# A graph network with a three-expert attention block: high and low fp32r parts for scores and averages, expert results through memory, and the output projection inside the experts' stage

## The chip, the cores and the metric

The kernel runs on one core of one Trainium2 chip. The metric is the device time of one execution in microseconds (us). Before the change it is 1388.28 us, the median of three runs (1385.33 to 1389.57).

## What is computed

Two parts follow each other: two layers of graph attention over 1250 nodes and 40000 edges (not touched here), and on their result `x` (1250 x 768, padded to 1280) a block of three attention "experts":

```python
qk = norm(x) @ Wqk + bqk                 # q and k, three experts of 256 channels
for e in range(3):
    qe, ke, ve = q[:, e], k[:, e], norm(x) @ Wv[e] + bv[e]
    if e == 0: qe = conv3(qe)            # three taps along the tokens
    att = softmax(causal(qe @ ke.T / 16))
    ys.append(att @ ve)
combined = concat(ys * gate_weight)      # top 2 of 3, by token and expert
out = x + combined @ Wp + bp
```

The causal mask leaves out later tokens, so a block of 128 tokens needs scores against itself and the blocks ahead of it.

## The kernel before

Tokens are ten blocks of 128 (`NB`). TensorE multiplies fp32 operands in two ways here. An fp32 product is one `matmul` that the trace shows as two records with a weight load each. An fp32r product is three matmuls (`split_products`): high by high, high by low, low by high part, where the high part is the value rounded to fp32r and the low part is the rest.

`turn_tokens` (L1406) normalizes x2, turns it and writes its parts `xnT`; it uses the buffer of `y` for x2. Then `run_experts` (L1596) is one block of engine programs with a loop over three experts. In each expert TensorE runs:

- four projections, q and k by two halves of 128 channels (L1682, fp32r, 54 matmuls each), alternately into the three banks `ps_a` and `ps_b`;
- `value(b)` (L1692, fp32r, 18 matmuls of 256 columns) into the only buffer `ps_v`;
- `score(i)` (L1705, fp32) into `ps_a`, `turn(i)` (L1713, transposes of `prob` into `ps_b`), `average(i)` (L1722, fp32) into `ps_y`.

The order is written out: value(0), score(0), value(1), then for i = 1 to 9 turn(i-1), score(i), for i up to 4 value(2i), average(i-1), value(2i+1), and last turn(9), average(9). ScalarE takes the projections out of their banks (with the taps' first product for q, L1762), then per block the exponential (L1771) and the copy of the turned block to `prob_T` (L1776); behind blocks 5, 6 and 7 it takes the high part of the next weights (L1386), whose low part is POOL's (L1391). VectorE adds the other two taps (L1794), biases the values (L1804), masks, takes the maximum and negates it (`softmax_max`, L1812 to L1817), and scales the average by the gate's share over the sum (`take`, L1822 to L1827) into `y`, which stays in SBUF. SP loads the next expert's weights, after the last expert those of the projection.

`project_out` (L1847) is a block of its own: POOL copies a block of `y` to `yt` (its place in a loop must be fixed, L1881), TensorE turns it (L1892), ScalarE and VectorE take high and low part (L1917, L1936), TensorE multiplies by `Wp` (L1902, 54 fp32r matmuls of 256 columns a block), VectorE adds bias and x (L1943, L1946), SP loads x (L1874), ScalarE's queue stores (L1921). Turning is one block ahead of multiplying.

Of the kernel before, what the change touches and what calls it, by code (L numbers as in the profile page):

```python
# [1595 lines left out]
def run_experts(nc, xnT, wqk, bqk, wv, bv, conv_w, conv_b, w_out, w, buffers, gate, share, ident, y):  # L1596


# [6 lines left out]
    with ExitStack() as ctx:  # L1605
# [5 lines left out]
        raw = sb("raw_q", [P, CT, NODES + 2], FP32)  # L1611
        qT, kT = sb("qT", [P, CT, NPAD], FP32), sb("kT", [P, CT, NPAD], FP32)
        v = sb("v", [P, NB, HD], FP32)
        future = sb("future", [P, P], FP32)
        prob = [sb(f"prob{u}", [P, NPAD], FP32) for u in (0, 1)]
        prob_T = [sb(f"prob_T{u}", [P, NB, P], FP32) for u in (0, 1)]
# [4 lines left out]
        ps_a, ps_b = ps("ps_scores", [P, 3 * BANK]), ps("ps_turned", [P, 3 * BANK])  # L1621
        ps_y, ps_v = ps("ps_y", [P, BANK]), ps("ps_v", [P, BANK])
        gate_shifted, gate_exp_ready, gate_order = sem("gate_shifted"), sem("gate_exp_ready"), sem("gate_order")
        thirds = ThirdsOfWeights(sem, "next", buffers, w)
        (loaded, consts, projected, a_free, b_free, y_free, q_raw, q_tap, order, tap_order, q_ready, k_ready, v_ready,
         scored, masked, max_ready, prob_ready, turned, summed, taken, values_done, v_free, v_projected) = (
            sem(n + "_x") for n in (
                "loaded", "consts", "projected", "a_free", "b_free", "y_free", "q_raw", "q_tap",
                "order", "tap_order", "q_ready", "k_ready", "v_ready", "scored", "masked", "max_ready", "prob_ready",
                "turned", "summed", "taken", "values_done", "v_free", "v_projected"))  # L1630
# [15 lines left out]
        @block.gpsimd  # L1646
        def _(pool):
            pool.memset(taps[:, 1:EXPERTS, :, 0:1], 0.0)
            pool.memset(taps[:, 1:EXPERTS, :, 1:2], 1.0)
            pool.memset(taps[:, 1:EXPERTS, :, 2:3], 0.0)  # L1650
            pool.memset(tap_bias[:, 1:EXPERTS, :], 0.0)
            pool.memset(raw[:, :, 0:1], 0.0)
            pool.memset(raw[:, :, NODES + 1:NODES + 2], 0.0)
            pool.memset(qT[:, :, NODES:NPAD], 0.0)
            pool.memset(future[:, :], 0.0).then_inc(consts, 1)
            pool.wait_ge(consts, 1)

            pool.affine_select(out=future[:, :], in_=future[:, :], compare_op=ALU.is_ge, fill=ABSENT, base=0,
                               pattern=[[-1, P]], channel_multiplier=1).then_inc(consts, 1)
            with pool.Fori(0, EXPERTS) as e:  # L1660
                thirds.low(pool, e)

        @block.tensor
        def _(pe):
            pe.sem_inc(y_free, 1)
            pe.sem_inc(v_free, 1)
            with pe.Fori(0, EXPERTS) as e:

                pe.wait_ge(thirds.split, e * 3 + 2)
                for i in range(2 * CT):  # L1670
# [5 lines left out]
                    else:  # L1676
                        pe.wait_ge(b_free, e * (NB + CT) + i // 2 + 1)
                    for n in range(0, NPAD, BANK):
# [8 lines left out]
                def value(b):  # L1687

                    pe.wait_ge(v_free, e * NB + b + 1)
                    for k in range(KT):  # L1690
                        for j, (left, right) in enumerate(split_products(xnT, w)):
                            last = pe.matmul(ps_v[:, 0:HD], left[:, k, b * P:(b + 1) * P], right[:, 2, k, :],  # L1692
# [6 lines left out]
                def score(i):  # L1699

                    pe.wait_ge(a_free, e * (NB + CT) + CT + i + 1)
                    for n in range(0, (i + 1) * P, BANK):
                        wide = min(BANK, (i + 1) * P - n)
                        for c in range(CT):
                            last = pe.matmul(ps_a[:, n:n + wide], qT[:, c, i * P:(i + 1) * P], kT[:, c, n:n + wide],  # L1705
                                             start=(c == 0), stop=(c == CT - 1))
                    last.then_inc(scored, 1)

                def turn(i):
                    pe.wait_ge(prob_ready, e * NB + i + 1)  # L1710
                    pe.wait_ge(b_free, e * (NB + CT) + CT + i + 1)
                    for s in range(i + 1):
                        last = pe.transpose(ps_b[:, s * P:(s + 1) * P], prob[i % 2][:, s * P:(s + 1) * P], ident[:, :])  # L1713
                    last.then_inc(turned, 1)

                def average(i):
# [27 lines left out]
        def _(act):  # L1744
            act.sem_inc(a_free, 1)
            act.sem_inc(b_free, 1)
            for i in (0, 1):
# [4 lines left out]
            with act.Fori(0, EXPERTS) as e:  # L1752
                for i in range(2 * CT):
                    g, c = divmod(i, CT)
                    of, free = ((ps_a, a_free), (ps_b, b_free))[i % 2]
                    bias = qk_bias[:, g, bass.ds(e, 1), c:c + 1].rearrange("p e c -> p (e c)")
                    act.wait_ge(projected, e * MINE + i + 1)
                    if g == 0:
                        act.activation(raw[:, c, 1:NODES + 1], of[:, 0:NODES], ACT.Identity, bias=bias).then_inc(free, 1)
                        act.wait_ge(free, e * (NB + CT) + 2)  # L1760

                        act.activation(qT[:, c, 0:NODES], raw[:, c, 0:NODES], ACT.Identity,  # L1762
                                       scale=taps[:, bass.ds(e, 1), c, 0:1].rearrange("p e t -> p (e t)"),
                                       bias=tap_bias[:, bass.ds(e, 1), c:c + 1].rearrange("p e c -> p (e c)")
                                       ).then_inc(q_tap, 1)
                    else:
                        act.activation(kT[:, c, :], of[:, 0:NPAD], ACT.Identity, bias=bias).then_inc(free, 1)
                for i in range(NB):
                    wide = (i + 1) * P
                    act.wait_ge(max_ready, e * NB + i + 1)  # L1770
                    act.activation(prob[i % 2][:, 0:wide], ps_a[:, 0:wide], ACT.Exp, scale=SCALE,  # L1771
                                   bias=cols[i % 2][:, 1:2], accum_out=cols[i % 2][:, 2:3]).then_inc(prob_ready, 1)
                    act.wait_ge(prob_ready, e * NB + i + 1)
                    act.sem_inc(a_free, 1)
                    act.wait_ge(turned, e * NB + i + 1)
                    act.activation(prob_T[i % 2][:, 0:i + 1, :], ps_b[:, 0:wide].rearrange("p (s t) -> p s t", t=P),  # L1776
                                   ACT.Copy).then_inc(b_free, 1)
                    if i in NEXT_WEIGHTS:
# [3 lines left out]
                        thirds.high(act, e, NEXT_WEIGHTS.index(i))  # L1782

        @block.vector
        def _(dve):
# [3 lines left out]
            with dve.Fori(0, EXPERTS) as e:  # L1789
                for c in range(CT):  # L1790

                    dve.wait_ge(q_tap, e * CT + c + 1)
                    for t in (1, 2):
                        last = dve.scalar_tensor_tensor(  # L1794
                            out=qT[:, c, 0:NODES], in0=raw[:, c, t:t + NODES],
                            scalar=taps[:, bass.ds(e, 1), c, t:t + 1].rearrange("p e t -> p (e t)"),
                            in1=qT[:, c, 0:NODES], op0=ALU.mult, op1=ALU.add)
                        last.then_inc(tap_order, 1)
                        dve.wait_ge(tap_order, e * 2 * CT + 2 * c + t)
                    dve.sem_inc(q_ready, 1)  # L1800

                def take_value(b):
                    dve.wait_ge(v_projected, e * NB + b + 1)
                    dve.tensor_tensor(v[:, b, :], ps_v[:, 0:HD],  # L1804
                                      v_bias[:, bass.ds(e, 1), :].rearrange("p e c -> p (e c)"), ALU.add).then_inc(v_ready, 1)
# [12 lines left out]

                def take(i):
# [7 lines left out]
                    dve.tensor_scalar(y[:, i, bass.ds(e * HD, HD)], ps_y[:, 0:HD], c[:, 3:4], None,  # L1827
                                      ALU.mult).then_inc(taken, 1)
# [5 lines left out]
                take_value(0)  # L1834
                softmax_max(0)
                take_value(1)
                for i in range(1, NB):
                    softmax_max(i)
                    if 2 * i < NB:
                        take_value(2 * i)  # L1840
                    take(i - 1)
                    if 2 * i < NB:
                        take_value(2 * i + 1)
# [3 lines left out]
def project_out(nc, y, w, bias, x, ident, out):  # L1847

    with ExitStack() as ctx:
        sb, ps, sem = scope(nc, ctx)  # L1850
        bias_row = sb("out_bias", [P, C_IN], FP32)
        yt = [sb(f"yt{u}", [P, C_IN], FP32) for u in (0, 1)]
        yT = [[sb(f"yT{part}{u}", [P, KT, P], FP32R) for part in (0, 1)] for u in (0, 1)]
        xt = [sb(f"xt_o{u}", [P, C_IN], FP32) for u in (0, 1)]
        out_t = [sb(f"out_t{u}", [P, C_IN], FP32) for u in (0, 1)]
        ps_t, ps_o = ps("ps_t_o", [P, 2 * BANK]), [ps(f"ps_o_o{u}", [P, 2 * BANK]) for u in (0, 1)]
        loaded, y_ready, turned, high_moved, moved, product, taken, out_ready = (
            sem(n + "_o") for n in ("loaded", "y_ready", "turned", "high_moved", "moved", "product", "taken",
                                    "out_ready"))
        x_in, stored = ([sem(f"{n}_o{u}") for u in (0, 1)] for n in ("x_in", "stored"))  # L1860
        block = ctx.enter_context(nc.Block())

        def rows_of(dram, b):
            return dram[bass.ds(b, 1), :, :].rearrange("b p c -> (b p) c")

        @block.sync
        def _(sp):
            sp.dma_start(bias_row[:, :], bias.partition_broadcast(P)).then_inc(loaded, 16)
            for u in (0, 1):
                sp.sem_inc(stored[u], 16)  # L1870
            for b, u, _ in blocks_by_two(sp):

                sp.wait_ge(out_ready, b + 1)
                sp.dma_start(xt[u][:, :], rows_of(x, b)).then_inc(x_in[u], 16)  # L1874

        @block.gpsimd
        def _(pool):
# [213 lines left out]
```

## Time and profile before

| | |
|---|---|
| median of three runs | 1388.28 us |
| the profiled execution's own time | 1391.34 us |
| its span in the trace | 1389.7 us |
| TensorE busy, share of the span | 85% |
| VectorE, ScalarE, POOL | 58%, 40%, 15% |
| first projection of the first expert starts | 937.6 us |
| last average of the third expert ends | 1303.0 us |
| last output product ends | 1383.9 us |

The shares are means over stages with different limits; the stages touched here lie behind 935 us. PE is TensorE's matmul side, PEld its weight loads, which overlap with matmuls; DVE is VectorE, ACT ScalarE. A matmul's duration in a row holds its way through the array, so the spacing of starts tells what a stream of them costs.

### The profile page before, as it was taken

To read this page: it belongs to the slowest core of one execution; us is meant where nothing else is said; L and a number is where in the kernel's file an instruction comes from. 1 tells how busy PE (TensorE), PEld (TensorE's weight loads), DVE (VectorE), ACT (ScalarE), POOL (GpSimd) and SP (SyncE) were. 2 spreads that over 40 slices of the span, in tenths; PEclk is the share of its full clock that TensorE was granted. 3 is DMA by queue.
4 is the path that set the end of the run, shared out by engine and by line. 5 is a ranking of instruction groups with operands and counts; after the bars stand their busy time and mean duration, and the time that the engine had idled before them with its cause. 6 is when DMAs were issued, how large, how long until landed. Compare 5 with 4: busy or idle time off the path is not lost. (4 is left out here: it accounts for less than half of the span.)

```text
span 1389.7 us, 17910 instructions
## 1 busy us (share of the span) xinstructions
PE 1180.2 (85%) x6229; PEld 971.3 (70%) x6229; DVE 800.8 (58%) x1742; ACT 550.4 (40%) x1017; POOL 211.0 (15%) x275
## 2 busy tenths in 40 slices
PE   2799999839999745999971999179999999999798
PEld 1466678628887534888861888158867886886698
DVE  7998979967799994322226698642232232123143
ACT  4887752228887732110115564241132123113110
POOL 5444522000000000211100000340020002002010
PEclk9899999959999987999985999579999999999899
DMA  4411112336123236222114022511001002000032
GB/s 142 148 60 52 58 43 84 155 103 228 53 76 99 80 106 212 87 76 75 46 55 136 26 87 69 192 44 52 1 24 46 0 0 68 0 0 23 35 110 94
DMA packets 49231, 105.85 MB, mean 76 GB/s; under 512 B 6139, under 2 KB 23135, under 8 KB 49166
## 3 DMA queue, kind: packets, MB, share of 16 engines
q1 hardware_dynamic: 44542, 90.39, 19.7%
q10 hardware_dynamic: 3456, 9.70, 1.9%
q0 software_dynamic: 1168, 4.95, 1.2%
q8 instruction: 34, 0.56, 0.2%
q14 instruction: 31, 0.25, 0.1%
HBM read 74.15 MB, written 30.87 MB: 76 GB/s over the span
## 5 line engine op out<-in xcount | busy, mean ns | idle before, releaser
L1361 PE MATMUL sums<-xl,weight 128*128 128x257 f32 x800 | 182.8, 387 | 26.9 <-DVE weight L1219 26.7
L1361 PEld LDWEIGHTS sums<-xl,weight 128*128 128x128 f32 x800 | 151.2, 192 | 58.3 <-DVE weight L1219 37.8
L1301 ACT ACTIVATE steep<-level_t,src_col 128x256 f32<-128x256 f32 (+1 forms) x170 | 102.4, 602 | 36.2 <-DVE weight L1212 22.3
L1212 DVE TENSOR_TENSOR weight<-steep,weight 128x256 f32<-128x256 f32 (+1 forms) x170 | 92.2, 542 | 31.0 <-ACT weight L1305 30.7
L1361 PE MATMUL sums<-xl_high,weight 128*128 128x512 f32 (+1 forms) x400 | 101.4, 345 | 9.9 <-DVE weight L1227 9.9
L1305 ACT ACTIVATE weight<-level_t,src_col 128x256 f32<-128x256 f32 (+1 forms) x170 | 102.3, 602 | 13.4 <-PE sums L1361 13.4
L1219 DVE SCALAR_TENSOR_TENSOR weight<-weight,table 128x256 f32<-128x256 f32 (+1 forms) x170 | 92.4, 543 | 0.0
L1391 POOL TENSOR_TENSOR w_expert_low<-w_raw,w_expert_high 128x1536 fp32r<-128x1536 f32 x12 | 41.2, 3440 | 321.7 <-ACT w_expert_high L1386 321.7
L728 PE MATMUL banks<-weight_high,xT 128*128 128x512 f32 x240 | 87.6, 418 | 1.4 <-DVE xT L393 1.4
L728 PE MATMUL banks<-skips_high,xT 128*128 128x512 f32 x240 | 86.5, 413 | 0.0
L966 PE MATMUL ps_w_p<-weight_high,xT_p 128*128 128x512 f32 (+1 forms) x320 | 81.6, 343 | 3.1 <-PE ps_t_p L950 2.4
L1361 PEld LDWEIGHTS sums<-xl_high,weight 128*128 128x128 f32 x400 | 70.3, 193 | 19.5 <-DVE weight L1227 10.2
L430 DVE TENSOR_SCALAR key_hot<-key_ids,key 128x360 bf16<-128x360 f16 x316 | 83.0, 323 | 0.3 <-DVE key L530 0.3
L682 PE MATMUL banks<-key_hot,lane_hot 128*128 128x360 bf16 x320 | 66.4, 333 | 17.4 <-ACT lane_hot L619 10.1
L966 PE MATMUL ps_s_p<-skips_high,xT_p 128*128 128x512 f32 (+1 forms) x320 | 79.9, 337 | 0.0
L1722 PE MATMUL ps_y<-v,prob_T 128*128 128x256 f32 x330 | 76.4, 380 | 4.0 <-ACT prob_T L1776 4.0
L615 ACT ACTIVATE distance<-lane_ids,minus_lane 128x128 bf16<-128x128 f16 x237 | 77.1, 388 | 5.9 <-PE banks L682 5.9
L1705 PE MATMUL ps_scores<-kT,qT 128*128 128x512 f32 (+3 forms) x216 | 76.0, 492 | 0.0
L1722 PEld LDWEIGHTS ps_y<-v,prob_T 128*128 128x128 f32 x330 | 61.3, 190 | 14.2 <-ACT prob_T L1776 4.7
L1203 POOL TENSOR_TENSOR stats<-stats,eps_half 128x1 f32<-128x1 f32 x20 | 8.0, 400 | 414.2 <-DVE stats L1251 414.2
L1361 PE MATMUL sums<-xl_low,weight 128*128 128x512 f32 x200 | 68.9, 344 | 0.0
L1902 PE MATMUL ps_o_o<-w_expert_high,yT 128*128 128x256 f32 x360 | 68.5, 289 | 0.0
(252 smaller groups left out, 2640.7 us busy)
## 6 DMA issues: line engine op xcount, KB each, us to landing
xl_rows<-xl_t SPq DMA_DIRECT2D x10, 514.0 KB, 3.4
xl<-xl_rows SPq DMA_DIRECT2D x4, 1285.0 KB, 9.4
skip<-out_p SPq DMA_DIRECT2D x10, 512.0 KB, 2.9
skip_t<-skip SPq DMA_DIRECT2D x10, 512.0 KB, 4.3
h<-h SPq DMA_DIRECT2D x10, 512.0 KB, 2.9
xt_p<-h SPq DMA_DIRECT2D x10, 512.0 KB, 4.7
w_raw<-in_L_ffn_Wqk SPq DMA_DIRECT2D x6, 768.0 KB, 6.6
level_t<-levels SPq DMA_DIRECT2D x16, 256.0 KB, 4.2
```

The lines of the kernel that those rows point to most:

```text
L430: last = dve.tensor_scalar(key_hot[:, u, j, :], key_ids[:, :], key[:, g * GROUP + j:g * GROUP + j + 1], None, ALU.is_equal)
L615: last = act.activation(distance[:, u, j, :], lane_ids[:, :], ACT.Square, bias=minus_lane[:, g * GROUP + j:g * GROUP + j + 1])
L728: last = pe.matmul(to[:, at:at + BANK], left[:, k, :], right[:, k, at:at + BANK], start=(k == 0 and i == 0), stop=(k == KT - 1 and i == le ...
L966: last = pe.matmul(to[:, n:n + wide], left[:, k, :], right[:, k, n:n + wide], start=(k == 0 and i == 0), stop=(k == kt - 1 and i == len(pa ...
L1212: dve.tensor_tensor(weight[n % WEIGHTS][:, 0:wide], steep[n % STEEP][:, 0:wide], weight[n % WEIGHTS][:, 0:wide], ALU.max).then_inc(larger_ ...
L1219: dve.scalar_tensor_tensor(out=weight[n % WEIGHTS][:, 0:wide], in0=weight[n % WEIGHTS][:, 0:wide], scalar=1.0, in1=table[:, s, first * P:f ...
L1301: act.activation(steep[n % STEEP][:, 0:wide], level[u][:, 0, 0:wide], ACT.Exp, bias=src_col[:, s, head, 0:1])
L1305: act.activation(weight[n % WEIGHTS][:, 0:wide], level[u][:, 1, 0:wide], ACT.Exp, bias=src_col[:, s, head, 1:2]).then_inc(exp_ready, 1)
L1361: last = pe.matmul(sums[r % 2][:, k, bank, 0:columns], of[:, k * P:(k + 1) * P], right, start=(s == 0 and i == 0), stop=(s == NB - 1 and i ...
L1705: last = pe.matmul(ps_a[:, n:n + wide], qT[:, c, i * P:(i + 1) * P], kT[:, c, n:n + wide], start=(c == 0), stop=(c == CT - 1))
L1722: last = pe.matmul(ps_y[:, 0:HD], prob_T[i % 2][:, s, :], v[:, s, :], start=(s == 0), stop=(s == i))
L1902: last = pe.matmul(ps_o[u][:, g * HD:(g + 1) * HD], left[:, k, :], right[:, g, k, :], start=(k == 0 and i == 0), stop=(k == KT - 1 and i = ...
```

## The change

Scores and averages become fp32r products: q, k, v and the turned probabilities each get a high part (ScalarE) and a low part (VectorE). The values are biased in their bank first and have two buffers, the second in the third bank of `ps_a`; value(1) moves ahead of score(0). Edges and padding are cleared by VectorE in each expert, as `raw` now shares its place with `prob`, and the sum of the taps, `q`, with `prob_T`. Each scaled average goes to a small tile `y_t` and from there by ScalarE's queue to memory (`y_rows`), and SP loads it again by blocks. The output projection has no block of its own: each engine goes on to it behind its loop, written out without loops and in the banks of the experts (its turning, high and low parts, products and closing sums are the steps of before); POOL's copies are gone, SP issues all its loads and stores. Cut to what matters:

```diff
@@ run_experts: banks @@
+        banks = ps("banks_x", [P, 8 * BANK])
+        ps_a, ps_b, ps_y = banks[:, 0:3 * BANK], banks[:, 3 * BANK:6 * BANK], banks[:, 6 * BANK:7 * BANK]
+        ps_v = [banks[:, 7 * BANK:7 * BANK + HD], banks[:, 2 * BANK:2 * BANK + HD]]
@@ run_experts: tensor @@
-                            last = pe.matmul(ps_a[:, n:n + wide], qT[:, c, i * P:(i + 1) * P], kT[:, c, n:n + wide],
-                                             start=(c == 0), stop=(c == CT - 1))
+                            for j, (left, right) in enumerate(split_products(qT, kT)):
+                                last = pe.matmul(ps_a[:, n:n + wide], left[:, c, i * P:(i + 1) * P], right[:, c, n:n + wide],
+                                                 start=(c == 0 and j == 0), stop=(c == CT - 1 and j == 2))
...
-                        last = pe.matmul(ps_y[:, 0:HD], prob_T[i % 2][:, s, :], v[:, s, :],
-                                         start=(s == 0), stop=(s == i))
+                        for j, (left, right) in enumerate(split_products(prob_T[i % 2], v)):
+                            last = pe.matmul(ps_y[:, 0:HD], left[:, s, :], right[:, s, :],
+                                             start=(s == 0 and j == 0), stop=(s == i and j == 2))
...
                 value(0)
+                value(1)
                 pe.wait_ge(q_ready, (e + 1) * CT)
-                pe.wait_ge(b_free, e * (NB + CT) + CT + 1)
+                pe.wait_ge(k_ready, (e + 1) * CT)
                 score(0)
-                value(1)
@@ run_experts: scalar @@
+                high_q(0)
+                high_k(0)
+                high_q(1)
+                high_k(1)
...
+                def store(i):
+                    act.wait_ge(taken, e * NB + i + 1)
+                    act.dma_start(y_rows[i, :, bass.ds(e * HD, HD)], y_t[i % 2][:, :]).then_inc(y_out[i % 2], 16)
+                high_value(0)
+                high_value(1)
+                exponential(0)
+                for i in range(1, NB):
+                    high_prob(i - 1)
+                    exponential(i)
+                    if 2 * i < NB:
+                        high_value(2 * i)
+                        high_value(2 * i + 1)
+                    if i >= 2:
+                        store(i - 2)
                     if i in NEXT_WEIGHTS:
...
                         thirds.high(act, e, NEXT_WEIGHTS.index(i))
+                high_prob(NB - 1)
+                store(NB - 2)
+                store(NB - 1)
@@ run_experts: vector @@
+                def low_k(c):
+                    dve.scalar_tensor_tensor(out=kT[1][:, c, :], in0=of[:, 0:NPAD],
+                                             scalar=qk_bias[:, 1, bass.ds(e, 1), c:c + 1].rearrange("p e c -> p (e c)"),
+                                             in1=kT[0][:, c, :], op0=ALU.add, op1=ALU.subtract).then_inc(k_ready, 1)
...
+                def low_prob(i):
+                    dve.wait_ge(prob_high, e * NB + i + 1)
+                    dve.tensor_tensor(prob_T[i % 2][1][:, 0:i + 1, :], ps_b[:, 0:(i + 1) * P].rearrange("p (s t) -> p s t", t=P),
+                                      prob_T[i % 2][0][:, 0:i + 1, :], ALU.subtract).then_inc(b_free, 1)
...
+                    dve.wait_ge(y_out[i % 2], e * (16 * NB // 2) + 16 * (i // 2) + 16)
+                    dve.tensor_scalar(y_t[i % 2][:, :], ps_y[:, 0:HD], c[:, 3:4], None, ALU.mult).then_inc(taken, 1)
...
-                take_value(0)
+                sum_taps(0)
+                low_q(0)
+                sum_taps(1)
+                low_k(0)
+                low_q(1)
+                low_k(1)
+                bias_value(0)
+                low_value(0)
+                bias_value(1)
+                low_value(1)
                 softmax_max(0)
-                take_value(1)
                 for i in range(1, NB):
+                    low_prob(i - 1)
                     softmax_max(i)
...
+                low_prob(NB - 1)
                 take(NB - 1)
 @@ the projection, behind the loops: sync and tensor @@
+            def load_y(b):
+                sp.wait_ge(y_out[b % 2], 16 * ((EXPERTS - 1) * (NB // 2) + b // 2 + 2))
+                if b >= 2:
+                    sp.wait_ge(out_turned, b - 1)
+                sp.dma_start(yt[b % 2][:, :], y_rows[b, :, :]).then_inc(yt_in[b % 2], 16)
+            def load_x(b):
+                if b >= 2:
+                    sp.wait_ge(out_ready, b - 1)
+                sp.dma_start(xt[b % 2][:, :], x[b, :, :]).then_inc(xt_in[b % 2], 16)
+            sp.wait_ge(values_done, EXPERTS)
+            sp.dma_start(bias_row[:, :], b_out.partition_broadcast(P)).then_inc(bias_in, 16)
+            for b in (0, 1):
+                load_y(b)
+                load_x(b)
+            for b in range(NB):
+                if b + 2 < NB:
+                    load_y(b + 2)
+                sp.wait_ge(out_ready, b + 1)
+                sp.dma_start(out[b, :, :], out_t[b % 2][:, :]).then_inc(out_left[b % 2], 16)
+                if b + 2 < NB:
+                    load_x(b + 2)
...
+            pe.wait_ge(a_free, EXPERTS * (NB + CT) + 1)
+            transposes(0)
+            thirds.wait(pe, EXPERTS - 1)
+            for b in range(NB):
+                if b + 1 < NB:
+                    transposes(b + 1)
+                products(b)
```

## Rows read from the trace of the kernel before

**Rows 1.** Stages: window, its length, busy time (and count) by engine, granted clock, DMA share, GB/s.

```profile
1223.50:1303.00 79.50, 76.75 (x419) 60.34 (x417) 24.96 (x67) 22.39 (x34) 10.29 (x3) 1.00 0.03 10
1312.00:1316.00 4.00, 4.00 (x21) 4.00 (x21) 0.96 (x1) 0.81 (x1) 0.83 (x1) 0.51 0.00 0
```

**Rows 2.** Timeline, third expert: start, us, engine, line, operation; score(9) and average(8) in fp32.

```profile
1287.69 4.46 PE L1705 MATMUL ps_scores<-kT,qT 128*128 128x512 f32 x12
1291.99 4.05 PE L1722 MATMUL ps_y<-v,prob_T 128*128 128x256 f32 x18
```

**Rows 3.** Timeline, third expert's projection: first of 36, first of 15 and next fp32r matmuls.

```profile
1202.81 0.40 PE L1682 MATMUL ps_scores<-xnT_high,w_expert_high 128*128 128x512 f32 x1
1204.20 0.19 PEld L1682 LDWEIGHTS ps_scores<-xnT_low,w_expert_high 128*128 128x128 f32 x1
...
1210.99 0.28 PE L1682 MATMUL ps_scores<-xnT_high,w_expert_high 128*128 128x256 f32 x1
...
1212.79 0.28 PE L1682 MATMUL ps_scores<-xnT_high,w_expert_high 128*128 128x256 f32 x1
```

**Rows 4.** Timeline, third expert: turn(4), the next weights, average(5), turn(6).

```profile
1258.23 0.74 PE L1713 MATMUL ps_turned<-ident,prob 128*128 128x128 f32 x5 [0.30 <-PE ps_v L1692]
...
1265.76 1.48 ACT L1386 ACTIVATE w_expert_high<-w_raw 128x1536 fp32r<-128x1536 f32 x1
...
1267.87 2.75 PE L1722 MATMUL ps_y<-v,prob_T 128*128 128x256 f32 x12
...
1270.87 0.99 PE L1713 MATMUL ps_turned<-ident,prob 128*128 128x128 f32 x7 [0.25 <-ACT prob L1771]
```

**Rows 5.** Chain that ended last, in order of time: the output projection's start.

```profile
1312.41 8.07 PE ps_o_o L1902 x54
1320.48 0.66 PE ps_t_o L1892 x6
1321.13 6.47 PE ps_o_o L1902 x54
```

**Rows 6.** Timeline, end of the third expert, with TensorE's idle time ahead in brackets.

```profile
1292.53 1.49 DVE L1815 TENSOR_REDUCE softmax<-ps_scores 128x1 f32<-128x1280 f32 x1
...
1295.88 1.25 PE L1713 MATMUL ps_turned<-ident,prob 128*128 128x128 f32 x10
...
1297.17 1.24 ACT L1776 ACTIVATE prob_T<-ps_turned 128x1280 f32<-128x1280 f32 x1 [1.51 <-PE ps_turned L1713]
1298.46 4.58 PE L1722 MATMUL ps_y<-v,prob_T 128*128 128x256 f32 x20 [1.33 <-ACT prob_T L1776]
...
1303.69 0.48 DVE L1827 TENSOR_SCALAR y<-ps_y,softmax 128x256 f32 x1 [0.15 <-DVE softmax L1824]
```

**Rows 7.** A store's issue; groups of the projection (busy, mean ns); DMA issues (us to landing).

```profile
1386.01 0.35 ACTq L1921 DMA_DIRECT2D out<-out_t  x1
...
L1936 DVE TENSOR_TENSOR yT<-ps_t_o,yT 128x768 fp32r<-128x768 f32 x10 | 9.6, 958 | 21.5 <-ACT yT L1917 15.9 <-DMA out_bias<-in_L_ffn_bp 5.6
...
L1917 ACT ACTIVATE yT<-ps_t_o 128x768 fp32r<-128x768 f32 x10 | 8.1, 812 | 67.4 <-DVE out_t L1946 54.1 <-PE ps_t_o L1892 13.3
...
x<-h SPq DMA_DIRECT2D x10, 384.0 KB, 2.6
...
xt_o<-x SPq DMA_DIRECT2D x10, 384.0 KB, 4.1
out<-out_t ACTq DMA_DIRECT2D x10, 384.0 KB, 4.4
```

**Rows 8.** Timeline, third expert: the first softmax, from its mask to its sum.

```profile
1226.53 0.30 DVE L1812 TENSOR_TENSOR ps_scores<-ps_scores,future 128x128 f32<-128x128 f32 x1
...
1227.64 0.19 ACT L1771 ACTIVATION_READ_ACCUMULATOR prob<-ps_scores,softmax 128x1 f32 x1
```

**Rows 9.** A long idle time of TensorE in an earlier stage: its timeline, then the stage table.

```profile
298.36 0.31 PE L763 MATMUL banks<-ident,level_p 128*80 128x128 f32 x1 [2.46 <-DVE level_p L592]
...
298.70:302.00 3.30, 0.00 (x0) 0.00 (x0) 0.00 (x0) 0.27 (x1) 0.00 (x0) 0.50 0.05 12
```

More of the change, by code:

```diff
@@ L1689, in value @@
                     pe.wait_ge(v_free, e * NB + b + 1)
+                    if b == 1:
+                        pe.wait_ge(a_free, e * (NB + CT) + CT + 1)
                     for k in range(KT):
                         for j, (left, right) in enumerate(split_products(xnT, w)):
[L1692 removed]
+                            last = pe.matmul(ps_v[b % 2], left[:, k, b * P:(b + 1) * P], right[:, 2, k, :],
                                              start=(k == 0 and j == 0), stop=(k == KT - 1 and j == 2))
@@ L1746, in _ @@
             act.sem_inc(b_free, 1)
+            for u in (0, 1):
+                act.sem_inc(y_out[u], 16)
             for i in (0, 1):
@@ L1768, in _, with bias_of @@
-                for i in range(NB):
+                def bias_of(g, c):
+                    return qk_bias[:, g, bass.ds(e, 1), c:c + 1].rearrange("p e c -> p (e c)")
+                for c in range(CT):
+                    of, free = ((ps_a, a_free), (ps_b, b_free))[c]
+                    act.wait_ge(projected, e * MINE + c + 1)
+                    act.wait_ge(edges_set, e + 1)
+                    act.activation(raw[:, c, 1:NODES + 1], of[:, 0:NODES], ACT.Identity, bias=bias_of(0, c)).then_inc(free, 1)
+                    act.wait_ge(free, e * (NB + CT) + 2)
+                    act.activation(q[:, c, 0:NODES], raw[:, c, 0:NODES], ACT.Identity,
+                                   scale=taps[:, bass.ds(e, 1), c, 0:1].rearrange("p e t -> p (e t)"),
+                                   bias=tap_bias[:, bass.ds(e, 1), c:c + 1].rearrange("p e c -> p (e c)")
+                                   ).then_inc(q_tap, 1)
@@ L1789, in _, with sum_taps @@
             with dve.Fori(0, EXPERTS) as e:
-                for c in range(CT):
+                dve.wait_ge(b_free, e * (NB + CT) + 1)
+                dve.memset(raw[:, :, 0:1], 0.0)
+                dve.memset(q[:, :, NODES:NPAD], 0.0)
+                dve.memset(raw[:, :, NODES + 1:NODES + 2], 0.0).then_inc(edges_set, 1)
+                def sum_taps(c):
                     dve.wait_ge(q_tap, e * CT + c + 1)
@@ L1838, in _ @@
                     softmax_max(i)
                     if 2 * i < NB:
-                        take_value(2 * i)
+                        bias_value(2 * i)
+                        low_value(2 * i)
                     take(i - 1)
                     if 2 * i < NB:
-                        take_value(2 * i + 1)
+                        bias_value(2 * i + 1)
+                        low_value(2 * i + 1)
+                low_prob(NB - 1)
                 take(NB - 1)
[L1847 to L1864, printed above, removed]
@@ L1883, in _, with transposes @@
+            for u in (0, 1):
+                sp.wait_ge(out_left[u], 16 * (NB // 2))
         @block.tensor
         def _(pe):
-            pe.sem_inc(turned, 2)
-            def transposes(b, u):
-                pe.wait_ge(y_ready, b + 1)
-                pe.wait_ge(moved, b + 1)
-                for k in range(KT):
-                    last = pe.transpose(ps_t[:, k * P:(k + 1) * P], yt[u][:, k * P:(k + 1) * P], ident[:, :])
-                last.then_inc(turned, 1)
-            def products(b, u):
-                pe.wait_ge(moved, b + 2)
-                pe.wait_ge(taken, b + 1)
+            def transposes(b):
+                pe.wait_ge(yt_in[b % 2], 16 * (b // 2 + 1))
+                if b:
+                    pe.wait_ge(moved, b)
+                for k in range(KT):
+                    last = pe.transpose(ps_t[:, k * P:(k + 1) * P], yt[b % 2][:, k * P:(k + 1) * P], ident[:, :])
+                last.then_inc(out_turned, 1)
@@ L1899, in products @@
+            def products(b):
+                pe.wait_ge(moved, b + 1)
+                if b >= 2:
+                    pe.wait_ge(out_taken, b - 1)
+                elif b == 1:
+                    pe.wait_ge(y_free, EXPERTS * NB + 1)
                 for g in range(3):
                     for k in range(KT):
-                        for i, (left, right) in enumerate(split_products(yT[u], w)):
-                            last = pe.matmul(ps_o[u][:, g * HD:(g + 1) * HD], left[:, k, :], right[:, g, k, :],
+                        for i, (left, right) in enumerate(split_products(yT[b % 2], w)):
+                            last = pe.matmul(ps_o[b % 2][:, g * HD:(g + 1) * HD], left[:, k, :], right[:, g, k, :],
@@ L1924, in _ @@
-            for u in (0, 1):
-                act.wait_ge(stored[u], 16 * (NB // 2 + 1))
+            for b in range(NB):
+                act.wait_ge(out_turned, b + 1)
+                if b >= 2:
+                    act.wait_ge(product, b - 1)
+                act.activation(yT[b % 2][0][:, :, :], ps_t[:, 0:C_IN].rearrange("p (k c) -> p k c", k=KT), ACT.Copy
+                               ).then_inc(high_moved, 1)
         @block.vector
         def _(dve):
-            dve.sem_inc(taken, 2)
@@ new lines, in _, with places_of_out @@
+            dve.wait_ge(bias_in, 16)
+            low_part(0)
+            for b in range(NB):
+                if b + 1 < NB:
+                    low_part(b + 1)
+                close(b)
+def places_of_out(nc, sb):
+    return {"bias_row": sb("out_bias", [P, C_IN], FP32), "yt": [sb(f"yt{u}", [P, C_IN], FP32) for u in (0, 1)],
+            "yT": [[sb(f"yT{part}{u}", [P, KT, P], FP32R) for part in (0, 1)] for u in (0, 1)],
+            "xt": [sb(f"xt_o{u}", [P, C_IN], FP32) for u in (0, 1)],
+            "out_t": [sb(f"out_t{u}", [P, C_IN], FP32) for u in (0, 1)]}
```

172 lines of the change are left out of this document (86 added, 86 removed).

## The prediction, made before the changed kernel was run

> **What bounds the kernel now.** I read the stage table first. From 1223.5 to 1303 us, the third expert after its projections, TensorE is busy 76.8 of 79.5 us at full clock, VectorE 25, ScalarE 22 [rows 1]. So this stage ends when TensorE's queue ends, and an operation on another engine costs only what TensorE waits for. Next I read the spacing of the products. An fp32 product is two matmul records: twelve records of score 9 (eight 512 and four 256 wide) take 4.46 us with a tail of some 0.17, and eighteen averages of 256 columns take 4.05: 0.43 us for each 512 wide record and 0.216 for each 256 wide one [rows 2]. An fp32r product is one record: 36 steps of 512 columns take 8.18 us, 0.227 each, and 15 steps of 256 take 1.80, 0.120 each [rows 3]. Third, the queues inside one expert. The value products fill TensorE up to block 4. From block 5 on each round is turn, score, then the average beside the softmax, and the softmax (mask, maximum, negation, exponential, its sum) decides: round 6 has its average start at 1267.87 and its turn at 1270.87, 3.0 us for an average of six times 0.432 = 2.6 [rows 4]. In round 9 the chain takes 3.7 and the average 3.9. Last the seam to the output projection: TensorE's last average ends at 1303.0, its first output product starts at 1312.4, and that block's 54 products take 8.07 instead of 6.47, because the clock is half until 1316 [rows 1, 5].
>
> **Scores.** Per expert there are ten chunks of 512 columns, two of 384, three of 256, three of 128, two products each. Before, a chunk takes 4 records: 1.72, 1.29, 0.86 and 0.43 us. After, it takes 6 fp32r records: 1.36 at 512, 1.04 at 384 (six times 384/2.4 GHz plus the 13 ns that the 256 and 512 wide rows have over theirs), 0.72 at 256. No fp32r row is 128 wide. Bounds: the transposes, 128 wide with a weight load each, step by 0.11 [rows 6], so 0.66; if such a matmul ran at fp32's own rate, 0.216, it would be 1.30. I take 0.66, since a transpose also is one record with one load. Sum: 23.7 before, 19.9 after, **-3.8 us** per expert of TensorE's work.
> The Trainium skill (TensorE: Matmul & The Clock Gate, Back-to-back issue gap) has a sustained spacing of 131 ns at 512 columns and 81 at 128. The 512 wide rows here step by 227, so the trace disagrees and decides; by the page the sixty wide score matmuls of an expert would take 5.8 us less again.
>
> **Averages.** 55 products per expert, 0.432 before, three times 0.120 after: **-4.0 us** of TensorE's work. Both together would be 23 us over three experts. Little of it stays, for these reasons.
>
> **Rounds 5 to 9.** The softmax chain is unchanged and starts when the score ends. From the start of the average to the next turn it is 3.0 us in round 6 [rows 4] and 3.7 in round 9 (1291.99 to 1295.71) [rows 2, 6], about 2.75, 3.0, 3.25, 3.5, 3.7 over the five. The averages shrink from 2.2..3.9 to 1.8..3.2 us and all lie below it: TensorE waits where it worked. What stays is the shorter score (0.1 to 0.9 us a round). Against it, the next expert's high parts (1.48 us on ScalarE [rows 4]) now stand ahead of `high_prob` and not behind it, with the issue of a store (0.35 [rows 7]). For block 5, counted from its exponential: 0.35 + 1.48 + 0.81 (high) + 0.96 (low, VectorE [rows 7]) + hops = 3.8 us, while turn and score take 3.2; so the average and the maximum behind the low part on VectorE are some 0.5 us late in rounds 6 and 7. From turn(4) to turn(9): 37.65 us before (1258.23 to 1295.88 [rows 4, 6]). After, each round is turn, score, lateness, chain: 5.45 + 6.75 + 7.3 + 7.8 + 8.2 = 35.5, **-2.1 us**.
>
> **Head.** Queue order changes: value(0), value(1), score(0), turn(0), where value(1) stood behind score(0) and covered the first softmax. VectorE now has bias and low part of value 1 (with ScalarE's high part between: three operations of 256 columns at some 0.43, the bias of such a block now, make 1.5 us after value(1) with their hops) ahead of softmax_max(0), and mask to summed exponential takes 1.3 us [rows 8]. So turn(0) starts 3.0 us after value(1), of which score(0) fills 0.66: **+2.3 us** idle. The scores and averages of blocks 0 to 4 give back 1.4 and the lost wait for the single value buffer some 0.5. Net **+0.4 us**. What covers the rest: the low parts of q and k end 3.1 us after the last projection (1.24 on ScalarE and 1.49 on VectorE, as a copy and a maximum of 1280 columns take [rows 6]), under 4.3 us of value(0) and value(1); bias and low part of each value hide under 2.16 us of the next value.
>
> **Tail.** average(9) waits for high_prob (1.24) as now, and then for low_prob of 1280 columns, 1.49 like the maximum [rows 6]; nothing is left to cover it: +1.55. Its ten products are 0.7 shorter: **+0.8 us**.
> Experts: 0.4 - 2.1 + 0.8 = -0.9 each, **-2.7 us** for three.
>
> **Seam.** Gone from this path are the end of the block with its cleared semaphores, POOL's copy and the bias row's load. After: transposes(0) follows average(9) at once (0.66); ScalarE's store(9) waits for take(9), 1.2 us after the average (1304.17 [rows 6]), and its issue stands ahead of high(0); then 0.81 high, 0.96 low [rows 7], transposes(1) 0.66: products start 4.1 us after the average, against 9.4. **-5.3 us**. The clock is half there now and may be after; bounds 0 and -1.6 more. I keep 0, as TensorE idles 2.7 us before transposes(1).
>
> **Results through memory.** Of the 30 stores, up to store(7) each has some 6 us before VectorE needs its buffer, and SP loads blocks 0 and 1 during expert 3. In the projection SP now issues out, x and y one behind the other, 1.15 MB in a period of 7.13 us (0.66 + 6.47 [rows 5]). The issue is 2.1 us behind the products; y must land within 5.0. One such transfer alone lands in 2.6 us, two together in 4.1 to 4.4 [rows 7], three by the same step in 5.5 to 6. The half us over counts half, as two buffers take turns: **+1 us** over eight blocks, bounds 0 and +4.
>
> **Clock.** New gaps in TensorE's queue: 2.3 us in each head, 2.9 in each tail (1.3 now). Rows: with the 1.33 us gap ahead of 1298.46 the clock stays full [rows 1, 6]; with 2.46 us of idle ahead of a single 0.31 us transpose at 298.36 it is half from 298.7 on [rows 9]. Once it fell, four us of busy products ran at half and cost 1.6 [rows 1, 5]. Price of one fall: 1.6 to 3 us. I take two falls in six gaps at 2 us, **+4 us**; bounds 0 and +18.
>
> **Sum:** -2.7 - 5.3 + 1 + 4 = -3.0 us against the profiled execution's own 1391.34 (span 1389.7 and 1.6 around it): 1388.3. That execution is 3.06 over the median of the three runs, 1388.28, so in terms of the median **1385.3 us**.
>
> **Rivals.** (a) The clock never falls in the gaps, and the projection starts at full clock: 1385.3 - 4 - 1.6 = 1379.7 us. For: the heads' gap is just below the one that has a fall. Chance 0.22. (b) The other side: half clock after nearly all six new gaps, 18 us in place of 4, 1399.3 us. It decides from five falls at 2.3 us on: then the falls cost more than all the rest saves and the measurement's 4.2 us. For: the tails' 2.9 us is longer than the 2.46 behind which it fell. Against: TensorE is otherwise busy around them, which it was not there. Chance 0.18. (c) fp32r at 128 columns runs at fp32's rate: three chunks, 18 matmuls of 0.106 more per expert, +5.7, 1391 us; no row excludes it. Chance 0.10. (d) The stores and loads of y bind: each of eight blocks of the projection waits 0.4 us more, +3, 1388.3 us. Chance 0.05. (e) The change does not do what it says: three loads per product don't overlap, each 0.19 long [rows 3]. Then an average product takes 0.57 and not 0.36, 55 of them 7.6 us more than before; the rounds can hide little of that, and the time is some 20 us up, 1405. Against: the projections' fp32r steps of 0.120, each with such a load. Chance 0.03. The forecast keeps 0.42.
>
> **Numbers.** The range takes (a), (c), (d) and most of (b): 1376 to 1398. A change under 0.3% (4.2 us) can't be told from none here, so faster means under 1384.1 and slower over 1392.4. The forecast's own range is 1381 to 1390: 0.17 of its chance below 1384.1, 0.23 the same, 0.02 above. Faster: 0.17 and (a), 0.39. Same: 0.23, (d) and 0.06 of (c), 0.34. Slower: (b), (e), the rest of (c) and of the forecast, 0.27. Cases of both signs hold most of the chance, and the likeliest lies within what counts as the same.
>
> **What would show it.** Right: average products at 0.36 us, TensorE idle before turns(5 to 9) on ScalarE's exponential, idle of 2.2 us before turn(0) and 2.9 before average(9) on VectorE, output products some 4 us behind the last average. Wrong: score chunks of 128 at 1.3 us; a granted clock under 0.9 within the experts (how many falls is the main doubt); waits of transposes for y; waits on low parts within rounds 1 to 4.

## The result, and the profile after the change

The changed kernel takes 1394.82 us (median of eight runs, 1391.86 to 1396.86) against 1389.33 before (median of eight): a ratio of 1.0041, 95% interval 1.0027 to 1.0055. It is slower by some 5.5 us. The forecast was 1385.3, a little faster; the measured time lies in its range, but on the other side of the kernel before.

The profiled execution took 1392.29 us, span 1390.2. It is one of the quicker of the eight, whose mean granted clock goes from 0.927 to 0.937. From the first expert's first projection to the last output product the profiled executions take 446.3 us before and 448.1 after, so only 1.8 of the 5.5 us stand in the two traces. The profiled execution of before lies 2.0 us above its median and that of the change 2.5 below; where the rest lies is not shown. First the queue of the third expert, answering to [rows 4, 6, 8], timeline of TensorE alone:

```profile
1229.82 0.78 PE L1718 MATMUL banks_x<-kT,qT 128*128 128x128 f32 x6
1233.51 0.33 PE L1726 MATMUL banks_x<-ident,prob 128*128 128x128 f32 x1 [2.91 <-ACT prob L1805]
1233.60 0.97 PE L1718 MATMUL banks_x<-kT,qT 128*128 128x256 f32 x6
...
1249.20 1.22 PE L1736 MATMUL banks_x<-v,prob_T 128*128 128x256 f32 x9
...
1261.09 0.73 PE L1726 MATMUL banks_x<-ident,prob 128*128 128x128 f32 x5 [0.30 <-PE banks_x L1704]
```

Score(0), six fp32r matmuls of 128 columns, takes 0.78 us with its tail, so 0.11 each, as the transposes do. (At this width the three fp32r matmuls of a product, 0.33, are dearer than its two fp32 records, which step by 0.11 too.) Average(2), nine matmuls, takes 1.22: less its tail 0.12 each, 0.36 a product. Between score(0) and turn(0) TensorE has nothing for 2.91 us. The chain of what ended last, in order of time, from that head to the projection:

```profile
1227.27 1.56 DVE kT L1871
...
1229.16 0.44 DVE banks_x L1879
1229.63 0.39 ACT v L1800
1230.05 0.43 DVE v L1884
...
1230.70 0.44 DVE banks_x L1879
1231.16 0.39 ACT v L1800
1231.58 0.43 DVE v L1884
...
1232.15 0.31 DVE banks_x L1891
...
1297.43 1.25 ACT prob_T L1813
1298.70 1.50 DVE prob_T L1900
1300.25 5.24 PE banks_x L1736 x30
...
1310.05 7.98 PE banks_x L2001 x54
...
1320.95 5.36 DMA yt<-y_rows
...
1327.23 6.47 PE banks_x L2001 x54
```

Before, this chain began only at the seam, with the load of the bias row, and was TensorE's alone from the first output product to the last. Now it leaves TensorE at five places: at the head (the low part of k, then bias, high and low part of value 0 and value 1 one behind the other, and only then the first softmax's mask), in the rounds from block 5 on (exponential and low part), in the tail (high and low part of ten blocks), at the seam (the last scaled average, then high and low part) and in the projection (loads of y). The tail's average has 30 matmuls and takes 5.24 us where 30 at 0.12 would take 3.6. The reason is in the stage table, whose columns are window, length, busy time by engine, granted clock, DMA share and GB/s:

```profile
989.50:992.50 3.00, 3.00 (x16) 3.00 (x16) 0.48 (x3) 0.56 (x2) 0.00 (x0) 0.50 0.00 0
1057.80:1060.80 3.00, 3.00 (x16) 3.00 (x16) 0.00 (x0) 0.00 (x0) 0.00 (x0) 0.50 0.00 0
1112.40:1115.40 3.00, 3.00 (x16) 3.00 (x16) 0.53 (x3) 0.56 (x2) 0.00 (x0) 0.50 0.00 0
1180.60:1183.60 3.00, 3.00 (x16) 3.00 (x16) 0.00 (x0) 0.00 (x0) 0.00 (x0) 0.50 0.00 0
1233.50:1236.50 3.00, 2.99 (x25) 2.99 (x26) 1.17 (x4) 0.84 (x3) 0.00 (x0) 1.00 0.00 0
1300.10:1303.10 3.00, 2.85 (x13) 2.85 (x14) 0.10 (x1) 0.00 (x0) 0.00 (x0) 0.50 0.00 0
1310.30:1313.30 3.00, 3.00 (x16) 3.00 (x16) 0.96 (x1) 0.59 (x1) 0.00 (x0) 0.50 0.00 0
```

These stretches stand behind the three heads, the three tails and the seam, in order of time. In six of the seven TensorE is busy all or nearly all the time, but at half clock: most have 16 matmuls in 3 us where the third head, which escaped, has 25. Such a drop to half clock behind a gap is called a fall from here on. TensorE's waits, summed from 935 us on (us, times, longest):

```profile
PE banks_x L1726 <- ACT prob L1805: 13.7, 15, 2.9
PE banks_x L1736 <- DVE prob_T L1900: 11.4, 9, 2.9
...
PE banks_x L1988 <- DMA yt<-y_rows: 1.4, 2, 1.2
```

The same two waits before:

```profile
PE ps_y L1722 <- ACT prob_T L1776: 4.0, 3, 1.3
...
PE ps_turned L1713 <- ACT prob L1771: 2.1, 6, 0.4
```

By stage: last projection to last average of the third expert 79.5 us before, 79.8 after, with one fall in it; last average to the first output product (the seam) 9.4 and 4.5; from there to the last output product 71.5 and 73.8. Before, the clock was half behind the seam too [rows 1].

### The profile page after: what moved, and what is told of

It reads as the page before. It is cut to its first block and busy times, and to the rows that moved or that the text cites. A ratio compares the mean times of both kernels' runs of the same rounds, so it can differ in the third digit from the quotient of the medians.

```text
span 1390.2 us, 18494 instructions
## 1 busy us (share of the span) xinstructions
PE 1164.5 (84%) x6502; PEld 988.6 (71%) x6502; DVE 854.3 (61%) x1823; ACT 568.7 (41%) x1053; POOL 203.6 (15%) x262
## 5 line engine op out<-in xcount | busy, mean ns | idle before, releaser
L1691 PE MATMUL banks_x<-xnT_high,w_expert_high 128*128 128x512 f32 (+1 forms) x216 | 77.8, 360 | 3.5 <-SPq L1376 3.5
L1736 PE MATMUL banks_x<-v,prob_T 128*128 128x256 f32 x495 | 70.1, 298 | 11.4 <-DVE prob_T L1900 11.4
L1691 PE MATMUL banks_x<-xnT_low,w_expert_high 128*128 128x512 f32 (+1 forms) x216 | 77.5, 359 | 0.0
L1691 PE MATMUL banks_x<-xnT_high,w_expert_low 128*128 128x512 f32 (+1 forms) x216 | 77.4, 358 | 0.0
L1736 PEld LDWEIGHTS banks_x<-v,prob_T 128*128 128x128 f32 x495 | 66.1, 205 | 14.5 <-DVE prob_T L1900 14.4
```

Of the source, the lines that this page charges most:

```text
L1691: last = pe.matmul(to[:, n:n + wide], left[:, g, k, c * P:(c + 1) * P], right[:, k, n:n + wide], start=(k == 0 and j == 0), stop=(k == KT ...
L1736: last = pe.matmul(ps_y[:, 0:HD], left[:, s, :], right[:, s, :], start=(s == 0 and j == 0), stop=(s == i and j == 2))
```

## The experiments

Theory 1: the work saved is what the forecast had, but it leaves gaps in TensorE's queue, and each costs twice, by itself and by the half clock behind it. Theory 2: in these stages TensorE is no longer what sets the time, so its clock costs nothing. Ratios are to the kernel before, run beside each experiment; the change itself has 1.0041.

**e1: the gaps filled, nothing else changed.**

```diff
+                def fill(bank):
+                    for _ in range(10):
+                        pe.matmul(banks[:, bank * BANK:bank * BANK + P], ident[:, :], ident[:, :], start=True, stop=True)
...
                 score(0)
+                fill(3)
...
                 turn(NB - 1)
+                fill(0)
                 average(NB - 1)
...
             transposes(0)
+            for _ in range(10):
+                pe.matmul(banks[:, 3 * BANK:3 * BANK + P], ident[:, :], ident[:, :], start=True, stop=True)
```

> The changed kernel with ten fp32 products of two constant 128x128 tiles (2.2 us, their result is never read) in each gap that it leaves in TensorE's queue: behind score(0), behind turn(9), and behind the projection's first transposes. The gaps stay as long as they are; only what TensorE does in them changes. Theory 1 (the gaps cost twice, by themselves and by the half clock that follows): no falls of the clock from the first expert on, six times 1.7 us and the seam's 1.5 come back, 1394.8 - 11 = about 1384 us, ratio to the kernel before 0.996. Theory 2 (TensorE is no longer what sets the time there, so its clock costs nothing): 1395 us, ratio 1.004. If the filling takes longer than the gap: slower than 1395.

Measured: 1381.0 us, ratio 0.9957 (0.9942 to 0.9973). TensorE does 2.2 us more work in each gap, and the kernel is 11.7 us faster than the changed one (0.0084 of 1389). Here and below such differences are taken between the ratios. The stage table of e1, one head and its values, one tail:

```profile
984.00:988.00 4.00, 3.38 (x30) 3.19 (x29) 1.95 (x7) 1.12 (x4) 0.00 (x0) 1.00 0.00 0
988.00:992.00 4.00, 4.00 (x36) 4.00 (x35) 1.87 (x7) 0.95 (x3) 0.00 (x0) 1.00 0.00 0
1053.00:1057.00 4.00, 3.69 (x31) 3.69 (x32) 0.26 (x1) 0.00 (x0) 0.00 (x0) 1.00 0.00 0
```

The clock is full in these stretches and in all others from 939.7 us to the last output product. Nothing of VectorE's or ScalarE's chains was shortened, so what came back is the clock alone. In the profiled executions first projection to last output product goes from 448.1 to 437.4 us, 10.6 less for the six falls that are gone: 1.7 to 1.8 us each. Theory 2 is ruled out. The Trainium skill (TensorE: Matmul & The Clock Gate, HAM oscillation — how this bites in real kernels) tells of the same effect: idle gaps between groups of products bring the half clock back, and the cost is paid again behind every one. The trace agrees for five of the six gaps and the seam, not for the third head's gap, which has no fall.

**e2: the head's order of before.**

```diff
                 value(0)
-                value(1)
...
                 score(0)
+                value(1)
...
                 bias_value(0)
+                softmax_max(0)
                 low_value(0)
                 bias_value(1)
                 low_value(1)
-                softmax_max(0)
```

ScalarE's exponential(0) likewise moves ahead of high_value(1).

> The changed kernel with the order of before at the head of each expert: value(0), score(0), value(1), and the first softmax ahead of value 1's bias and parts on VectorE and ScalarE. Theory 1: the 2.9 us gap ahead of turn(0) goes, in its place TensorE waits some 1.2 us for the low part of k ahead of score(0), too short for the clock to fall: 3 x (1.7 + 1.7) = -10 us, 1385 us, ratio 0.997. Theory 2 (the clock costs nothing): only 3 x 1.7, 1390 us. If score(0) waits for k as long as turn(0) did: no change, 1395.

Measured: 1383.28 us, ratio 0.9964 (0.9953 to 0.9976), -10.7 us. Its waits:

```profile
PE banks_x L1718 <- DVE kT L1871: 3.7, 3, 1.2
PE banks_x L1736 <- DVE prob_T L1900: 11.5, 9, 2.9
```

As expected score(0) now waits 1.2 us for k in each expert, the 2.9 us gap is gone, the tails' stay. Its profiled execution has no fall at the heads; nor has it one at the seam, where the change has, though the seam was not touched. This one misplaced block of work cost twice what the whole change does.

**e3: y loaded one block earlier.**

```diff
+            load_y(2)
             for b in range(NB):
-                if b + 2 < NB:
-                    load_y(b + 2)
+                if b + 3 < NB:
+                    load_y(b + 3)
                 sp.wait_ge(out_ready, b + 1)
```

> The changed kernel with each load of y issued one block earlier in SP's queue, ahead of the wait for the output of the block before. In the trace the projection's ten blocks take 73.8 us where they took 71.5. Theory: TensorE waits for y three or four times because the load stands behind out_ready; issued earlier it is hidden: -2.3 us, 1392.5 us, ratio 1.002. Rival (the transfers are bound by their sum, out, x and y together): they only move, 1395.

Measured: 1391.14 us, ratio 1.0024 (1.0012 to 1.0036). The intervals of the two ratios overlap, so the size is uncertain, but the traces show the step itself: no transpose waits for y any more, and in e7, which has this edit too, the chain of the projection is TensorE's alone again, with blocks as in [rows 5]:

```profile
1299.28 0.66 PE banks_x L2007 x6
1299.93 6.47 PE banks_x L2020 x54
1306.41 0.66 PE banks_x L2007 x6
```

**e4: the projection in an engine block of its own.** The block of the experts is closed and a new one opened ahead of the projection; queues, banks and memory stay.

> The changed kernel with the projection in an engine block of its own again, everything else as it is: the merging undone alone. Theory: the end of the block holds back the loads of the bias row and of y 0, which take 4 us to land, where the changed kernel has them in place: +5 us, 1400 us, ratio 1.008. Rival (merging was worth nothing, since store(9), high and low part and transposes make the seam anyway): 1395 to 1396.

Measured: 1399.87 us, ratio 1.0091 (1.0075 to 1.0107), +7 us. The timeline behind its last average, which ends at 1305.7:

```profile
1307.63 0.34 SPq L1971 DMA_DIRECT2D out_bias<-in_L_ffn_bp  x1
1308.02 0.42 SPq L1962 DMA_DIRECT2D yt<-y_rows  x1
...
1313.16 1.51 PE L1992 MATMUL banks_x<-ident,yt 128*128 128x128 f32 x6 [7.45 <-DMA yt<-y_rows]
```

The loads can't be issued before the new block starts, and TensorE waits 7.45 us. Last average to first output product takes 12.2 us here against the change's 4.5. This execution also has falls behind all six gaps and a longer stretch at half clock at the seam. So the merging is worth 5 us by the medians and 7 by the ratios, part of it the clock's.

**e5: the tail in two pieces.** For block 9 only, the turned block is parted and averaged in pieces of four and six blocks:

```diff
+                    if i == NB - 1:
+                        pe.wait_ge(half_low, e + 1)
+                    else:
+                        pe.wait_ge(b_free, e * (NB + CT) + CT + i + 2)
...
                     for s in range(i + 1):
+                        if i == NB - 1 and s == HALF:
+                            pe.wait_ge(b_free, e * (NB + CT) + CT + i + 2)
```

> The changed kernel with the last block of each expert turned, parted and averaged in two pieces (four blocks, then six): average(9) starts when the low part of the first four is ready. Theory 1 (gap and the clock behind it): TensorE's gap ahead of average(9) shrinks from 2.85 to some 0.75 us, and no fall follows: 3 x (2.1 + 1.7) = -11 us, 1383.5 us, ratio 0.996. Theory 2 (gap alone): 3 x 2.1, 1388.5 us, ratio 1.000. If the next expert waits anyway: no change, 1.004.

Measured: 1382.28 us, ratio 0.9959 (0.9945 to 0.9972), -11.4 us. The waits say that of the tails' 2.85 us no more than 0.8 is left:

```profile
PE banks_x L1745 <- DVE prob_T L1957: 2.3, 3, 0.8
```

Its heads are those of the change, and they show that the same gap need not have the same end. Timeline and stage table, second and third expert:

```profile
1106.90 0.33 PE L1728 MATMUL banks_x<-ident,prob 128*128 128x128 f32 x1 [2.91 <-ACT prob L1814]
...
1224.64 0.48 PE L1728 MATMUL banks_x<-ident,prob 128*128 128x128 f32 x1 [2.91 <-ACT prob L1814]
```

```profile
1107.00:1110.00 3.00, 3.00 (x26) 3.00 (x27) 1.17 (x4) 0.84 (x3) 0.00 (x0) 1.00 0.00 0
1224.80:1227.80 3.00, 3.00 (x15) 3.00 (x16) 1.17 (x4) 0.66 (x3) 0.00 (x0) 0.50 0.00 0
```

**e6: averages in fp32 again.** One `v` and one `prob_T`, `pe.matmul(ps_y[:, 0:HD], prob_T[i % 2][:, s, :], v[:, s, :])` and neither's high and low parts; scores as changed.

> The changed kernel with the averages as fp32 products again (one v and one prob_T, no high and low parts of either); scores stay in fp32r, the head's order stays. It undoes the averages' half of the change. Theory: their three fp32r products save little (blocks 0 to 3 and 9 only, 1.4 us an expert), since beside the softmax they are hidden, and they cost the low part in the tail (1.5 us and the clock's 1.7), 1.1 us of value 1's parts and the clock's 1.7 in the head, and some 1 us of lateness: -4.6 to -5.5 an expert, -14 to -16 us, 1379 to 1381 us, ratio 0.993. Rival (TensorE's work counts in full): 55 x 0.072 x 3 = +12 us, 1407, ratio 1.013.

Measured: 1379.65 us, ratio 0.9936 (0.9923 to 0.995), -14.6 us. The averages' half of the change removes 12 us of TensorE's work and yet makes the kernel 15 us slower, all told.

**e7: everything closed, fp32r throughout.** e2, e3 and e5 together, and the next weights' high part behind `high_prob`:

```diff
                     high_prob(i - 1)
+                    if i - 1 in NEXT_WEIGHTS:
...
+                        thirds.high(act, e, NEXT_WEIGHTS.index(i - 1))
                     exponential(i)
```

> The changed kernel, fp32r throughout, with the head's order of before (e2), the early load of y (e3), the last block in two pieces (e5) and the next weights' high part behind high_prob again. Theory: all gaps but the seam's and 1.2 us in each head are gone, so the gains add up: -11 - 2.5 - 11 - 2 = 1368 us, ratio 0.985. Rival (one gap is filled by the other's time, or the clock falls at the seam for it): 1373 to 1378.

Measured: 1371.25 us, ratio 0.9873 (0.9858 to 0.9888). That is 23 us under the changed kernel, where the parts' sum gives 24.5 (10.7 + 2.4 + 11.4) and, by the expectation, 2 more for the weights, which were not run alone. The expected 1368 lies 3 us under it. The seam can account for part of that: e2's profiled execution had no fall there, e7's has one (1.7 us). The rest was not isolated.

**e8: scores fp32r, averages fp32, with e2 and e3.**

> Scores in fp32r, averages in fp32 (e6), with the head's order of before (e2) and the early load of y (e3). Theory: e6's 1380 less y's 2.5 and some 0.5 us an expert of the head: 1376 us, ratio 0.991. It tells whether the averages' fp32r products are worth having once the gaps are closed: e7 some 8 us faster if yes (by the tail's and the first blocks' shorter averages and the fall of the clock that neither has), equal if not.

Measured: 1376.6 us, ratio 0.9912 (0.9897 to 0.9927). That is 5.4 us slower than e7, where 8 were expected. e7 also has the next weights' high part moved (put at 2 us, not run alone), and e8 has not. So with the gaps closed the averages' fp32r products are worth some 3 to 5 us; with the gaps open, they cost 15.

**e9: scores in fp32 again.** `pe.matmul(ps_a[:, n:n + wide], q[:, c, i * P:(i + 1) * P], kT[:, c, n:n + wide])`, no parts of q and k; averages as changed.

> The changed kernel with the scores as fp32 products again (q and k without high and low parts); averages stay in fp32r. It undoes the scores' half of the change. Theory: scores stand in TensorE's queue with nothing beside them that would decide, so their fp32r saving (3.9 us an expert of TensorE's work) is real but for the 1 us an expert in rounds 6 and 7 in which the average waits for its low part anyway, and some 0.6 us of the head, where the low part of k holds back value 0's and value 1's bias: +2.3 to 2.9 an expert, +7 to +9 us, 1402 to 1404 us, ratio 1.010. Rival (128 wide fp32r or the new parts eat it): 1395, ratio 1.004 or less.

Measured: 1399.15 us, ratio 1.0075 (1.0062 to 1.0089): +4.7 us, less than expected. Its waits:

```profile
PE banks_x L1724 <- ACT prob L1799: 15.0, 18, 2.4
PE banks_x L1734 <- DVE prob_T L1881: 8.6, 3, 2.9
```

The sign is right and the averages of rounds 6 and 7 no longer wait. The head's gap is 2.4 us in place of 2.9, and in its profiled execution the clock falls behind one head of three (two in the change's). That would account for 1.7 of the missing 2 to 4 us; it was not isolated, and the rest is open.

**e10: e7 with the seam filled as in e1.**

> e7 with ten fp32 products of constant tiles behind the first transposes of the projection, as in e1's seam. Theory: the last 3 us gap is filled, the clock stays full through the first output products: -1.6 us, 1369.7 us, ratio 0.986. Rival (nothing left at the seam): 1371, ratio 0.987.

Measured: 1369.12 us, ratio 0.9855 (0.984 to 0.987), the fastest version. The difference to e7 is in the expected direction, 2.1 us by the medians for 1.6, but the two intervals overlap. The traces show the step: behind the seam e7 has half clock, e10 full.

```profile
1290.80:1293.80 3.00, 3.00 (x16) 3.00 (x15) 0.96 (x1) 0.81 (x1) 0.00 (x0) 0.50 0.34 83
...
1292.00:1295.00 3.00, 3.00 (x28) 3.00 (x27) 0.54 (x1) 0.00 (x0) 0.00 (x0) 1.00 0.31 114
```

## Why the prediction was wrong, by its own steps

- **Scores**: right. 0.11 us for a 128 wide fp32r matmul; rival (c) is out.
- **Averages**: right, 0.36 a product, and right that little of it stays; e6 shows that as built they cost more than they save.
- **Rounds 5 to 9**: right. turn(4) to turn(9) is 35.0 us (1261.09 to 1296.09) in the third expert, against 35.5 forecast and 37.65 before.
- **Head**: the mechanism right, its size too small. turn(0) starts 3.7 us after value(1) and not 3.0. The step took 1.5 us for value 1's three operations behind value(1); but VectorE gets to value 0's only when k's low part is through (1228.8), and value 1's queue behind them, 0.9 us late. 0.7 us an expert, 2 in all.
- **Tail**: right, 2.85 us of gap for 2.9.
- **Seam**: right, 4.5 us for 4.1. e4 bears it out.
- **Results through memory**: undersized, 2.3 us for 1, inside its bounds. That y lands too late is right (e3), but its parts were not: y is issued 2.9 us behind the products (1318.05 to 1320.95) and not 2.1, since the issues of out and x stand ahead of it, and it lands in 5.4, 4.4 and 4.2 us in the three places on the chain, where 5.5 to 6 was taken.
- **Clock**: this step failed. It had the gaps, the threat and the price, and then took two falls in six gaps at 2 us, 4 us. The profiled execution has five in the six gaps, 8.5 us at 1.7, and one at the seam, where the kernel before has half clock as well; e1 puts all of it at 11.7 us. Without any half clock the forecast's terms give -8.6 us, as in rival (a); e1, which has none behind its gaps, stands 6.0 under the kernel before. So the sign hung on this one term: with 8.5 in place of 4 the forecast's sum is +1.5, and with head, seam, memory and rounds as measured but the clock at 4 it is still -0.7. With all of them as measured it is some +3.8, if the third expert's rounds stand for all; the profiled pair differs by 1.8 in these stages and the medians by 5.5.

What happened is rival (b), on a smaller scale: its number of falls, five, was met, its price was not, since a fall costs 1.7 us and not 2.3 to 3. (The range was said to take most of (b), but ends at 1398, under (b)'s own 1399.3.) "TensorE is otherwise busy around them" was counted against it; e5 and the stage table of the change show that full queues on both sides do not protect a 2.9 us gap.

## What to carry to other kernels

A gap in TensorE's queue of some 3 us is not priced by its length: add the stretch at half clock behind it (here 1.7 us), for most of the gaps and not for a third. So when an operation on TensorE gets cheaper at the price of new operations on others, ask at each place where its work runs out (first and last block of a loop) what covers the new chain; the change here was worth 1.4% once its first softmax, its last block, its weights, its loads and its seam were seen to, and lost 0.4% without. Whether the kernel before would gain from the same remedies (its seam is at half clock too) was not run. Where order is written out by hand, a reordering that comes along with a change deserves its own line in the sum: here it alone cost 10.7 us.

## What the runs showed of the hardware

Gaps between full queues, in all profiled executions: behind 2.85 and 2.91 us the clock fell 25 times in 27 (heads and tails of the change, e3 and e4, tails of e2 and e9, heads of e5), behind e9's 2.4 us once in three, and behind gaps of 1.24 to 1.40 us (heads of e2 and e7, heads and tails of e6) never. Length alone does not decide: at the seam, behind six transposes and ahead of the output products, gaps of 3.06 and 3.07 us had a fall in six executions (the change, e5 to e9) and none in e2 and e3. What decides between them is not shown. The stretch behind e3's seam:

```profile
1308.10:1311.10 3.00, 3.00 (x26) 3.00 (x27) 0.96 (x1) 0.81 (x1) 0.00 (x0) 1.00 0.37 91
```

In one execution of e5 the same 2.91 us gap had half clock behind it in the third expert and full clock in the second. Filling a gap with products whose result nobody reads made the changed kernel 0.8% faster.
